# A macaron transformer block on one core: the first attention's scores begun earlier, and given five PSUM banks at the end

## The chip, the cores and the metric

The kernel runs on one core of one Trainium2 chip. The metric is the device time of one execution in microseconds. Three runs of the kernel before gave 1540.47, 1540.61 and 1542.62 us, a median of 1540.61 us. Five engines work side by side, each through its own list of instructions in order: TensorE (PE: matmuls and transposes), VectorE (DVE), ScalarE (ACT), GpSimd (POOL) and SyncE (SP, which issues the transfers). They wait for each other by semaphores. TensorE writes into PSUM, which has eight banks; a bank holds one result of 128 x 512 numbers.

## The reference, cut to what matters

The whole computes, on 2048 tokens of width 128, a chain of residual layers: a mixture-of-experts FFN, an attention (A0), the same FFN again (F0b), a second FFN, a second attention, that FFN again. The change is in A0 alone. With `x` of shape (1, 2048, 128), 16 heads of width 8 and a latent of 64 for each head, it is

```
q_lat = (x @ Wq_down).reshape(b, t, H, L)      # the same for k and v
q = concat([q_lat @ Wq_up_c, rope(q_lat @ Wq_up_e)])
k = concat([k_lat @ Wk_up_c, rope(k_lat @ Wk_up_e)])
scores = einsum('bhqd,bhkd->bhqk', q, k) / sqrt(DH)
scores = where(causal, scores, -inf)
att = softmax(scores)
y = einsum('bhqk,bhkd->bhqd', att, v_lat @ Wv_up)
return y.transpose(...).reshape(b, t, c) @ Wc
```

on the layer-normalised `x`, and its result is added to `x`.

## The kernel before, in words

**Tiling.** The 2048 tokens are 16 tiles of 128, or 4 groups of 512. The 16 heads are worked on in 4 quads of 4 heads. Causal attention leaves 16 x 17 / 2 = 136 blocks of 128 x 128 (queries by keys) for each head; `BLOCKS` is this number, and a block in the schedule stands for all four heads of the quad.

**Two passes.** For each quad the kernel first takes the row maxima (steps `MX`, line 1223 on PE): it multiplies queries by keys into a PSUM bank, and DVE takes the maximum of the bank (line 1350), with the causal mask added where the diagonal is in it (line 1347, then a short read of the accumulator). The negated maxima are put into two more columns of the queries (`MC`, `NM`: DVE, ACT, DVE), the queries are transposed again (`TB`), and POOL makes four copies, one for each head, masked to the head's rows (`MASK`, line 1422). Then come the scores (steps `S`, line 1241 on PE): keys by queries, with the maximum already taken off by the two columns, so that ACT takes the exponential straight from the bank (line 1324) and writes the probabilities `prob`. PE multiplies these with the values (line 1204, `a0_pe_values`) into bank 7. A *unit* is one tile of keys against one group of queries for the four heads: four score matmuls, four exponentials, and the values matmuls of the unit before. On the diagonal POOL zeroes what is over it (`CAUSAL`, line 1412) before the values are taken. At the end of a group ACT copies bank 7 (line 1277), PE transposes it (`TO`), and DVE divides. In the last quad the output product follows (`YT`, `WC`), and the first steps of the next FFN (`P0` to `P4`).

**What sets the order.** `a0_steps` gives each step a number, its *position*, sorts by it, and every engine walks the same list (`a0_walk`) and does what is its own. A quad's maxima take the positions from `base + 4` to `base + 136` (`m_at`), with `base` = 136 times the quad; its scores lie `LAG` = 76 positions later (`s_at`), so they share the time with the next quad's maxima. The first 76 positions of quad 0 hold no scores, and the last 76 of quad 3 no maxima. `RAW` and `BUILD` (ACT, then POOL, lines 1397 and 1400) build the next quad's queries and keys; `TQ` and `TK` transpose them; `KS` (POOL, line 1430) copies the transposed keys for the scores and `VQ` (ACT) picks the quad's values.

**Banks.** The maxima, the transposes, the output product and the `P` steps go round banks 0 to 3: each is given the next of four, and PE waits until the last user of that bank is read (`a0_wait_bank`). The scores go round banks 4 to 6: score number `i` of a quad goes to bank `4 + i % 3`, and PE waits until the exponential three back is done:

```
pe.wait_ge(exp0_done, SS * quad + (i - 2 if i > 2 else 0) + CREDIT)
nc.tensor.matmul(ps[:, 4 + i % 3, jd * P:], keys, queries[:, jd * P:], start=True, stop=True).then_inc(s0_ps, 1)
```

ACT waits besides, before a unit's exponentials, until the values of the unit two before are done, since `prob` has room for two units.

Of the kernel before, what the change touches and what calls it, by code (L numbers as in the profile page):

```python
# [24 lines left out]
ACT = mybir.ActivationFunctionType  # L25
# [3 lines left out]
P = 128  # L29
# [4 lines left out]
GROUPS = TOKENS // GW  # L34
# [5 lines left out]
QUADS = HEADS // 4  # L40
# [4 lines left out]
SCALE0 = DH ** -0.5  # L45
# [19 lines left out]
def program(nc, d, out, layers=LAYERS):  # L65
    ctx = ExitStack()
    with ctx:
# [89 lines left out]
        with ExitStack() as s:  # L157
            prob = sb("prob", [P, 8, GW], F32, s)
# [60 lines left out]
        ps = ctx.enter_context(nc.psum_tensor("ps", [P, 8, GW], F32))  # L219
# [79 lines left out]
        s0_ps = sem("s0_ps")  # L299
        exp0_done = sem("exp0_done")  # L300
# [777 lines left out]
        BLOCKS = TILES * (TILES + 1) // 2  # L1078
        LAG = 76

        def a0_steps():

            steps = []
            before = [0, 10, 36, 78, BLOCKS]
            for quad in range(QUADS):
                base = quad * BLOCKS
                m_at = lambda blocks: base + 4 + blocks * (BLOCKS - 4) / BLOCKS
                s_at = lambda blocks: base + LAG + 0.2 + blocks * (BLOCKS - 4) / BLOCKS
                before_at = lambda blocks: s_at(blocks) - BLOCKS
                add = lambda at, kind, *args: steps.append((at, quad, kind) + args)  # L1090
                item = 0
                for g in range(GROUPS):
# [17 lines left out]
                                done += (k1 - k0) / P / 4  # L1110
                    add(end - 0.01, "MC", g)
                    add(end + 1, "NM", g)
                    tb = (tb - 1, base + LAG - 3.5, base + LAG + 10, tb)[g]
                    add(tb, "TB", g)
                    add(tb + 1.5, "MASK", "TB", g, 0)
                    add(tb + 2.5, "MASK", "TB", g, 1)
# [15 lines left out]
                if quad == QUADS - 1:  # L1132
                    add(s_at(BLOCKS) + 3, "YT", 3)
                    add(s_at(BLOCKS) + 4, "WC", 3)
                    if begun("F0b"):
                        for k, blocks in enumerate((76, 98, 104, None, 114)):
                            if blocks:
                                add(s_at(blocks), "P%d" % k, 0)
                for g in range(GROUPS):
                    add(before_at(before[3] + 16 * (g + 1)) + (2 if g < 3 else 0.1), "VQ", g)  # L1140
                    add(before_at(before[3] + 16 * (g + 1)) + 2 if g < 3 else m_at(before[3]) + 1, "KS", g)
            steps.append((0.5, 0, "MW"))
            steps = sorted(steps, key=lambda s: s[0])

            placed, users = [], []
            for step in steps:
                if step[2] in ("TQ", "TK", "MX", "TB", "TO", "YT", "WC", "P1", "P2", "P4"):
                    placed.append((step, len(users) % 4, users[-4] if len(users) > 3 else None))
                    users.append(step)
                else:  # L1150
                    placed.append((step, None, None))
            return placed
# [5 lines left out]
        def a0_walk(eng, act_on, first, last):  # L1158
            for (at, quad, kind, *args), bank, before_it in a0_order:
                if first <= at < last:  # L1160
                    act_on(eng, quad, kind, args, bank, before_it and (before_it[1], *before_it[2:]))

        MX_CREDIT = 1000
        MXS, SS = 160, 160
# [27 lines left out]
        def a0_pe_values(pe, quad, g, kt):  # L1192
# [12 lines left out]
                                        start=kt == 0, stop=kt == 4 * g + 3)  # L1205
            last.then_inc(pv_ps, 1)

        def a0_pe_step(pe, quad, kind, args, bank, before_it):
            a0_wait_bank(pe, before_it)
            if kind in ("TQ", "TK"):  # L1210
                g, = args
                pe.wait_ge(stack_done, 8 * quad + 2 * g + 2)
# [17 lines left out]
            elif kind == "S":  # L1230
# [6 lines left out]
                for hd in (2 * half, 2 * half + 1):  # L1237
                    i = 4 * u + hd
                    keys, queries = kT_s[:, kt * P:(kt + 1) * P], qT_b[g % 2][hd]
                    pe.wait_ge(exp0_done, SS * quad + (i - 2 if i > 2 else 0) + CREDIT)  # L1240
                    nc.tensor.matmul(ps[:, 4 + i % 3, jd * P:], keys, queries[:, jd * P:], start=True, stop=True).then_inc(s0_ps, 1)  # L1241
                if half and kt:
                    a0_pe_values(pe, quad, g, kt - 1)
                elif half and g:
# [34 lines left out]
        def a0_act_step(act, quad, kind, args, bank, before_it):  # L1279
# [27 lines left out]
            elif kind == "NM":  # L1307
                g, = args
                act.wait_ge(mxc_done, 4 * quad + g + 1)
                nc.scalar.activation(qstack[:, tiles(g), :, QUAD_K], mxm0[:, g % 2, :, :], ACT.Copy, scale=-1.0).then_inc(nm_hi_done, 1)  # L1310
            elif kind == "TB":
                g, = args
                act.wait_ge(tb_ps, 4 * quad + g + 1)
                if not first or g:
                    act.wait_ge(bm_done, 8 * quad + 2 * g)
                nc.scalar.activation(qn_b[:], ps[:, bank, :], ACT.Copy).then_inc(tb_done, 1)
            elif kind == "S":
                g, kt, half = args
                jd, u = a0_jd(g, kt), a0_unit(g, kt)
                act.wait_ge(pv_ps, 40 * quad + u - 1 + RING)  # L1320
                for hd in (2 * half, 2 * half + 1):
                    i = 4 * u + hd
                    act.wait_ge(s0_ps, SS * quad + i + 1)
                    nc.scalar.activation(prob[:, (u % 2) * 4 + hd, jd * P:], ps[:, 4 + i % 3, jd * P:], ACT.Exp, scale=SCALE0).then_inc(exp0_done, 1)  # L1324
                if kt == 0 and g and half:
                    a0_act_values(act, quad, g - 1)
            elif kind == "PVL":
                a0_act_values(act, quad, GROUPS - 1)
            elif kind == "YT":
                g, = args  # L1330
                act.wait_ge(ye_ps, g + 1)
                nc.scalar.activation(qT_m[:, 0, g, :], ps[:, bank, :], ACT.Copy).then_inc(ye_hi_done, 1)
            elif kind == "P1":
                pre_act_xT(act, f0b_n, 0, bank)
            elif kind == "P2":
                route0_act(act, f0b_r)
# [712 lines left out]
```

## Time and profile before

| what | value |
|---|---|
| median of three runs | 1540.61 us |
| profiled execution, its own time | 1535.45 us |
| its span, first to last instruction | 1533.3 us |
| mean granted clock of TensorE | 0.968 |
| A0's maxima, first quad's first | 271.4 us |
| A0's first score | 320.3 us |
| A0's last score | 795.3 us |

The profile is of one execution. Its span is what lies between the first and the last instruction; the execution's own time holds what is around it too, and it is 5.2 us below the median of the runs. Shares of busy time over the whole span are averages over stages with different bounds, so the stages are read one by one. A matmul's end is modelled, so its length includes the way through the array; matmuls that follow each other start much closer together than one is long. The granted clock is a share of full speed (2.4 GHz); 0.50 is the lower of its two levels (1.2 GHz).

### The profile page before, as it was taken

The numbers are of one execution on the slowest core, as the hardware profiler recorded it, in microseconds if no ns is written. First come the engines' busy times: TensorE is split into PE (matmuls) and PEld (weight loads), VectorE is DVE, ScalarE is ACT, GpSimd is POOL, SyncE is SP. The second block draws the span as 40 slices with busy tenths as digits, with TensorE's granted clock in tenths as the row PEclk, the third lists the DMA queues.
The fourth block names the chain that finished last, engine by engine and source line by source line (L and its number), as shares of the span: only waits on it lengthen the run. The fifth ranks groups of instructions, "written<-read, shape, count | busy, mean of one in ns | idle before, by whom it ended". The sixth has DMA issues, their size and how long they took to land.

```text
span 1533.3 us, 21371 instructions
## 1 busy us (share of the span) xinstructions
PE 1414.8 (92%) x7180; PEld 1010.3 (66%) x7180; DVE 1103.4 (72%) x2583; ACT 944.4 (62%) x1635; POOL 418.6 (27%) x536
## 2 busy tenths in 40 slices
PE   4899996899999999999989999988998799988997
PEld 3688884555555555555437888767776589866776
DVE  6656786887777777777416777877788777767775
ACT  3668882157766767766768888745654455445554
POOL 8000002442351441421100000864553000024554
PEclk9999998689999999999999999999999899999999
DMA  6111110000000000000002211032331100022232
GB/s 192 47 42 43 42 41 1 1 1 1 1 1 1 1 1 1 1 1 1 1 0 99 96 45 54 28 111 84 111 111 62 42 15 15 8 83 84 111 111 82
DMA packets 23948, 68.06 MB, mean 44 GB/s; under 512 B 2592, under 2 KB 13088, under 8 KB 19552
## 3 DMA queue, kind: packets, MB, share of 16 engines
q1 hardware_dynamic: 23120, 66.67, 12.6%
q8 instruction: 57, 0.93, 0.2%
q14 instruction: 51, 0.42, 0.1%
q10 hardware_dynamic: 720, 0.04, 0.0%
HBM read 65.26 MB, written 1.44 MB: 44 GB/s over the span
## 4 chain that ended last, share of the span: by engine, by line
PE 68%; DVE 17%; ACT 7%; issue 6%; POOL 2%; DMA 0%; DVEq 0%; ACTq 0%; POOLq 0%; SPq 0%
PE ps L483 12%; PE ps L485 12%; PE ps L484 12%; PE ps L1223 9%; PE ps L1241 9%; PE ps L1204 9%; DVE hs L984 3%; ACT hs_hi L926 3%; DVE hs_lo L957 2%; PE ps L1631 1%; ACT prob L1324 1%; DVE ps L1347 1%; DVE h_lo L776 1%; DVE xn L459 1%; DVE mx L1350 1%
## 5 line engine op out<-in xcount | busy, mean ns | idle before, releaser
L1324 ACT ACTIVATE prob<-ps 128x512 f32<-128x512 f32 (+3 forms) x640 | 299.6, 538 | 130.7 <-PE ps L1241 128.2
L1350 DVE TENSOR_REDUCE mx<-ps 128x1 f32<-128x384 f32 (+2 forms) x384 | 220.0, 602 | 64.2 <-PE ps L1223 64.1
L1223 PE MATMUL ps<-kT_m,qT_m 128*128 128x512 f32 (+3 forms) x640 | 220.3, 425 | 5.5 <-POOL qT_m L1422 1.9
L765 ACT ACTIVATE h<-ps,b1T 128x512 f32<-128x512 f32 x256 | 167.1, 682 | 78.6 <-PE ps L485 63.9
L776 DVE TENSOR_TENSOR h_lo<-h,h_hi 128x1024 fp32r<-128x1024 f32 x128 | 160.6, 1255 | 58.8 <-ACT h_hi L770 58.8
L1223 PEld LDWEIGHTS ps<-kT_m,qT_m 128*128 128x128 f32 x640 | 116.8, 198 | 126.9 <-DVE mx L1350 58.4
L1347 DVE CUSTOM_DVE_ANT_0 ps<-ps,maskw 128x512 f32<-128x512 f32 (+3 forms) x256 | 155.9, 625 | 36.4 <-PE ps L1223 35.9
L957 DVE TENSOR_TENSOR hs_lo<-hs,hs_hi 128x512 fp32r<-128x512 f32 x136 | 113.3, 833 | 75.3 <-ACT hs_hi L926 74.4
L926 ACT ACTIVATE hs_hi<-hs 128x512 fp32r<-128x512 f32 x136 | 85.9, 631 | 124.7 <-DVE hs L984 124.7
L879 POOL TENSOR_TENSOR sgw<-sg,cwb1a 128x512 f32<-128x512 f32 x64 | 85.5, 1337 | 275.9 <-ACT sg L943 269.9
L1204 PE MATMUL ps<-prob,vq 128*32 128x512 f32 (+3 forms) x1280 | 150.1, 541 | 1.4 <-POOL prob L1412 1.2
L770 ACT ACTIVATE h_hi<-h 128x1024 fp32r<-128x1024 f32 x128 | 135.8, 1061 | 4.1
L1241 PE MATMUL ps<-qT_b,xT_hi 128*128 128x512 f32 (+3 forms) x384 | 122.7, 392 | 4.2 <-ACT prob L1324 3.7
L483 PE MATMUL ps<-xT_hi,M 128*128 128x512 f32 x272 | 111.8, 411 | 5.5 <-ACT sg L943 3.1
L483 PE MATMUL ps<-h_hi,W 128*128 128x512 f32 x256 | 102.7, 401 | 11.9 <-DVE h_lo L776 11.9
L485 PE MATMUL ps<-xT_hi,M 128*128 128x512 f32 x272 | 108.2, 398 | 0.0
L483 PE MATMUL ps<-xT_hi,W 128*128 128x512 f32 x256 | 107.4, 419 | 0.8 <-DVE x L1375 0.8
L484 PE MATMUL ps<-xT_lo,M 128*128 128x512 f32 x272 | 107.9, 397 | 0.0
L879 POOL TENSOR_TENSOR sgw<-sg,cwb1b 128x512 f32<-128x512 f32 x64 | 87.5, 1370 | 67.3 <-ACT sg L943 63.2
L485 PE MATMUL ps<-xT_hi,W 128*128 128x512 f32 x256 | 102.5, 400 | 0.0
L484 PE MATMUL ps<-xT_lo,W 128*128 128x512 f32 x256 | 102.3, 400 | 0.0
L484 PE MATMUL ps<-h_lo,W 128*128 128x512 f32 x256 | 100.1, 391 | 0.0
(229 smaller groups left out, 2889.2 us busy)
## 6 DMA issues: line engine op xcount, KB each, us to landing
cwb<-cwd SPq DMA_DIRECT2D x32, 512.0 KB, 3.7
cwb1a<-cwd SPq DMA_DIRECT2D x16, 1024.0 KB, 4.7
cwb1b<-cwd SPq DMA_DIRECT2D x16, 1024.0 KB, 4.6
wraw<-in_W SPq DMA_DIRECT2D x16, 256.0 KB, 3.3
m1raw<-in_m SPq DMA_DIRECT2D x1, 3264.0 KB, 12.8
tabq<-in_rope SPq DMA_DIRECT2D x8, 256.0 KB, 3.0
tabk<-in_rope SPq DMA_DIRECT2D x4, 512.0 KB, 4.1
a0raw<-in_a0down SPq DMA_DIRECT2D x1, 1536.0 KB, 10.4
```

The costliest lines, as they stand in the source:

```text
L483: nc.tensor.matmul(o, w_hi, m_hi, start=start, stop=False)
L484: nc.tensor.matmul(o, w_hi, m_lo, start=False, stop=False)
L485: return nc.tensor.matmul(o, w_lo, m_hi, start=False, stop=stop)
L765: nc.scalar.activation(h[:, c, :], ps[:, c, :], ACT.Gelu, bias=b1T[:, e * CH + c:e * CH + c + 1]).then_inc(h_done, 1)
L776: nc.vector.tensor_tensor(h_lo[:, slot:slot + 2, :], h[:, 2 * pair:2 * pair + 2, :], h_hi[:, slot:slot + 2, :], ALU.subtract).then_inc(h_l ...
L879: nc.gpsimd.tensor_tensor(sgw[:, j % 2, :], sg[:, (j + 1) % 3, :], cwb1[q % 2][:, j % CW1, :], ALU.mult).then_inc(sgw_done, 1)
L1204: last = nc.tensor.matmul(ps[32 * hd:32 * hd + 32, 7, jd * P:], vq[:, kt, 9 * hd:9 * hd + 32], prob[:, (u % 2) * 4 + hd, jd * P:], start=k ...
L1223: nc.tensor.matmul(o, qT_m[:, g % 2, hd, t * P:(t + 1) * P], kT_m[:, k0:k1], start=True, stop=True).then_inc(mx_ps, 1)
L1241: nc.tensor.matmul(ps[:, 4 + i % 3, jd * P:], keys, queries[:, jd * P:], start=True, stop=True).then_inc(s0_ps, 1)
L1324: nc.scalar.activation(prob[:, (u % 2) * 4 + hd, jd * P:], ps[:, 4 + i % 3, jd * P:], ACT.Exp, scale=SCALE0).then_inc(exp0_done, 1)
L1347: nc.vector.tensor_tensor_reduce(out=ps[:, bank, 0:w], in0=ps[:, bank, 0:w], in1=maskw[:, GW - w:], scale=1.0, scalar=NEG, op0=ALU.add, op ...
L1350: nc.vector.tensor_reduce(out=mx0[:, g % 2, t, hd, c:c + 1], in_=ps[:, bank, 0:w], axis=AX.X, op=ALU.max).then_inc(mx_done, 1)
```

## The change

Four things change in A0's written order; no arithmetic changes.

- Quad 0's scores of its first three groups (blocks 0 to 77) get positions from a table `FILL`, linear between its points: block 0 at position 30, block 10 at 54, block 36 at 96, block 78 at 151.9. From block 78 on, and in the other quads, positions are as they were.
- In quad 0 the transposes `TB` of groups 1 to 3 come four positions behind their maxima; groups 1 and 2 were held back until 72.5 and 86 before.
- Quad 0's `KS` and `VQ` get positions of their own (6 + `before[g]` and 8 + `before[g]`, so 6 to 84 and 8 to 86).
- In quad 3 the scores of the last group, from number 96 on, go round five banks, 4, 5, 6, 0 and 1, and from number 99 on PE waits for the exponential five back. From that group's second half step on, all other users take banks 2 and 3 in turn; that half step waits for the last users of banks 0 and 1.

```diff
+        FILL = ((0, 30), (10, 54), (36, 96), (78, 151.9))
+
+        def spread_at(blocks):
+
+            for (b0, p0), (b1, p1) in zip(FILL, FILL[1:]):
+                if blocks < b1:
+                    return p0 + (blocks - b0) * (p1 - p0) / (b1 - b0)
...
-                s_at = lambda blocks: base + LAG + 0.2 + blocks * (BLOCKS - 4) / BLOCKS
-                before_at = lambda blocks: s_at(blocks) - BLOCKS
+                s_at = lambda blocks: spread_at(blocks) if quad == 0 and blocks < before[3] else base + LAG + 0.2 + blocks * (BLOCKS - 4) / BLOCKS
+                before_at = lambda blocks: base - BLOCKS + LAG + 0.2 + blocks * (BLOCKS - 4) / BLOCKS
...
-                    tb = (tb - 1, base + LAG - 3.5, base + LAG + 10, tb)[g]
+                    tb = (tb - 1, base + LAG - 3.5, base + LAG + 10, tb)[g] if quad else (tb - 1, tb, tb, tb)[g]
...
-                for g in range(GROUPS):
+                for g in range(GROUPS if quad else 0):
...
+            for g in range(GROUPS):
+                steps.append((5 + before[g] + 3, 0, "VQ", g))
+                steps.append((5 + before[g] + 1, 0, "KS", g))
...
-            placed, users = [], []
+            placed, held, turn, narrow = [], {}, 0, False
             for step in steps:
                 if step[2] in ("TQ", "TK", "MX", "TB", "TO", "YT", "WC", "P1", "P2", "P4"):
-                    placed.append((step, len(users) % 4, users[-4] if len(users) > 3 else None))
-                    users.append(step)
+                    bank = 2 + turn % 2 if narrow else turn % 4
+                    placed.append((step, bank, held.get(bank)))
+                    held[bank] = step
+                    turn += 1
+                elif step[1:6] == (QUADS - 1, "S", GROUPS - 1, 0, 1):
+                    placed.append((step, None, (held[0], held[1])))
+                    narrow = True
...
+        S_BANKS = (4, 5, 6, 0, 1)
+        LAST_S = 96
+
+        def a0_s_bank(quad, i):
+
+            return 4 + i % 3 if quad < QUADS - 1 or i < LAST_S else S_BANKS[(i - LAST_S) % 5]
...
-                    pe.wait_ge(exp0_done, SS * quad + (i - 2 if i > 2 else 0) + CREDIT)
-                    nc.tensor.matmul(ps[:, 4 + i % 3, jd * P:], keys, queries[:, jd * P:], start=True, stop=True).then_inc(s0_ps, 1)
+                    apart = 4 if quad == QUADS - 1 and i >= LAST_S + 3 else 2
+                    pe.wait_ge(exp0_done, SS * quad + (i - apart if i > 2 else 0) + CREDIT)
+                    nc.tensor.matmul(ps[:, a0_s_bank(quad, i), jd * P:], keys, queries[:, jd * P:], start=True, stop=True).then_inc(s0_ps, 1)
...
-                    nc.scalar.activation(prob[:, (u % 2) * 4 + hd, jd * P:], ps[:, 4 + i % 3, jd * P:], ACT.Exp, scale=SCALE0).then_inc(exp0_done, 1)
+                    nc.scalar.activation(prob[:, (u % 2) * 4 + hd, jd * P:], ps[:, a0_s_bank(quad, i), jd * P:], ACT.Exp, scale=SCALE0).then_inc(exp0_done, 1)
```

## Rows read from the trace of the kernel before

**Rows 1.** The page, busy us (share of the span) and instructions of each engine.

```profile
PE 1414.8 (92%) x7180; PEld 1010.3 (66%) x7180; DVE 1103.4 (72%) x2583; ACT 944.4 (62%) x1635; POOL 418.6 (27%) x536
```

**Rows 2.** Windows: stretch in us, its length, busy us (instructions) by engine, granted clock.

```profile
core 0: us, PE busy (x) PEld busy (x) DVE busy (x) ACT busy (x) POOL busy (x), PEclk, DMA share, GB/s
291.00:320.30 29.30, 28.19 (x71) 16.20 (x70) 28.58 (x76) 3.49 (x9) 6.52 (x11) 0.64 0.00 1
...
442.80:564.60 121.80, 120.33 (x706) 66.74 (x705) 92.27 (x241) 84.57 (x188) 41.84 (x77) 1.00 0.00 1
753.10:790.10 37.00, 34.14 (x201) 15.26 (x197) 8.13 (x35) 28.54 (x56) 0.50 (x1) 1.00 0.01 1
```

**Rows 3.** Timeline of DVE, maxima stage: start us, length, operation, count, [idle before].

```profile
301.55 1.01 DVE L1350 TENSOR_REDUCE mx<-ps 128x1 f32<-128x384 f32 x2
...
302.48 0.55 DVE L1347 CUSTOM_DVE_ANT_0 ps<-ps,maskw 128x384 f32<-128x384 f32 x1
```

**Rows 4.** Timeline of PE at positions 30 and 151.9, quad 1's and 2's first scores.

```profile
290.34 1.50 PE L1223 MATMUL ps<-kT_m,qT_m 128*128 128x384 f32 x3
...
389.88 0.73 PE L1241 MATMUL ps<-qT_b,xT_hi 128*128 128x512 f32 x2
...
442.76 0.63 PE L1241 MATMUL ps<-xT_lo,xT_hi 128*128 128x512 f32 x2
...
564.56 0.63 PE L1241 MATMUL ps<-xT_lo,xT_hi 128*128 128x512 f32 x2
```

**Rows 5.** Timeline of quad 3's last group: extra work of PE, a unit, a diagonal unit.

```profile
767.78 0.60 PE L470 MATMUL ps<-identf,xn 128*128 128x128 f32 x4
...
772.54 0.27 PE L483 MATMUL ps<-gate_hi,xT_hi 128*128 128x8 f32 x1
...
773.90 0.95 PE L1241 MATMUL ps<-qT_b,xT_hi 128*128 128x512 f32 x3
...
787.42 0.96 PE L1241 MATMUL ps<-qT_b,xT_hi 128*128 128x512 f32 x3
788.01 2.06 ACT L1324 ACTIVATE prob<-ps 128x512 f32<-128x512 f32 x4 [0.61 <-PE ps L1241]
...
788.66 0.50 PE L1241 MATMUL ps<-qT_b,xT_hi 128*128 128x512 f32 x1 [0.28 <-ACT prob L1324]
...
789.09 1.07 PE L1204 MATMUL ps<-prob,vq 128*32 128x512 f32 x8
...
790.09 0.79 PE L1241 MATMUL ps<-qT_b,xT_hi 128*128 128x384 f32 x3
...
793.02 1.24 ACT L1324 ACTIVATE prob<-ps 128x256 f32<-128x256 f32 x4 [0.76 <-PE ps L1241]
```

**Rows 6.** Timeline of ACT: the table load ahead of the first exponential.

```profile
320.81 1.28 ACT L1324 ACT_TABLE_LOAD   x1 [0.86 <-PE ps L1241]
```

**Rows 7.** Timeline of POOL: a causal mask, a key copy, a build, four head masks.

```profile
324.24 0.64 POOL L1412 TENSOR_SCALAR_AFFINE_SELECT prob<-prob 128x512 f32<-128x512 f32 x1 [0.57 <-ACT prob L1324]
324.86 0.62 POOL L1430 TENSOR_SCALAR xT_hi<-kT_m 128x512 fp32r<-128x512 f32 x1
325.45 0.56 POOL L1397 TENSOR_SCALAR qstack<-xn 128x128 fp32r<-128x128 f32 x2
...
327.14 0.46 POOL L1400 TENSOR_TENSOR kstack<-xn,kstack 128x128 fp32r<-128x128 f32 x1
...
333.16 2.71 POOL L1422 TENSOR_SCALAR xT_lo<-qn_b,headmask 128x512 fp32r<-128x512 f32 x4 [1.14 <-ACT qn_b L1316]
```

**Rows 8.** Windows cut where the granted clock changes, columns as in rows 2.

```profile
291.50:298.30 6.80, 5.69 (x17) 2.57 (x16) 6.77 (x20) 1.46 (x5) 4.47 (x7) 1.00 0.01 2
298.30:318.40 20.10, 20.10 (x44) 11.89 (x45) 20.10 (x53) 0.60 (x1) 1.11 (x2) 0.50 0.00 0
318.40:330.00 11.60, 9.93 (x53) 5.75 (x51) 8.87 (x22) 8.53 (x21) 9.39 (x20) 0.98 0.00 1
```

More of the change, by code:

```diff
@@ L1160, in a0_walk @@
                 if first <= at < last:
-                    act_on(eng, quad, kind, args, bank, before_it and (before_it[1], *before_it[2:]))
+                    act_on(eng, quad, kind, args, bank, before_it and (before_it if kind == "S" else (before_it[1], *before_it[2:])))
         MX_CREDIT = 1000
@@ L1206, in a0_pe_values @@
             last.then_inc(pv_ps, 1)
+        S_BANKS = (4, 5, 6, 0, 1)
+        LAST_S = 96
+        def a0_s_bank(quad, i):
+            return 4 + i % 3 if quad < QUADS - 1 or i < LAST_S else S_BANKS[(i - LAST_S) % 5]
         def a0_pe_step(pe, quad, kind, args, bank, before_it):
-            a0_wait_bank(pe, before_it)
+            if kind != "S":
+                a0_wait_bank(pe, before_it)
+            elif before_it:
+                for _, of_quad, *user in before_it:
+                    a0_wait_bank(pe, (of_quad, *user))
             if kind in ("TQ", "TK"):
```

## The prediction

> **What bounds the kernel now.** I read the page first: TensorE (PE) is busy 92% of the span [rows 1]. That is an average, so I cut the first attention (A0) into stages with the view by windows [rows 2]. Its four quads are one written schedule; I call a number of that schedule a position. The reader is to see three regimes.
>
> *Maxima alone*, from 270 to 320 us. From 291.0 to 320.3 VectorE (DVE) is busy 28.58 of 29.30 us, ScalarE (ACT) 3.49, and TensorE's clock is granted at 0.64 of full speed [rows 2]. A trio of maxima (two plain, one masked) fills DVE without a hole [rows 3]. DVE is the bound, and PE has room.
>
> *Maxima and scores together.* From quad 1's first score (442.76) to quad 2's (564.56) are 121.80 us for 136 positions, 0.896 us per position [rows 4]; in that window PE is busy 120.33 of 121.80 us, DVE 92.27 and ACT 84.57 [rows 2]. PE is the bound.
>
> *Scores alone*, from 753.1 to 790.1 us: ACT is busy 28.54 of 37.00 us and DVE 8.13 [rows 2]. A full unit (four score matmuls, four exponentials, the values of the unit before) repeats every 2.67 us: 787.42 to 790.09 [rows 5]. ACT's four exponentials take 2.06 us and then ACT idles 0.61 us, since PE is in the values matmuls (789.09 to 790.09) and only then writes scores again; PE in turn idles 0.28 us at the fourth score, whose bank is still being read. Neither engine is full: the ring of three banks is the bound.
>
> **Part 1, quad 0's scores spread from position 30 on.** No work is added or dropped. Position 30 lies between the 39th and the 40th maximum, that is between the first and the second of the run of three that PE starts at 290.34, so at 290.8 us [rows 4]; position 151.9, from which old and new order agree, is quad 0's score of the last group at 389.88 [rows 4]. So 99.1 us stand for 122 positions, with 78 of quad 0's 136 blocks of scores in them both before and after.
>
> What PE needs for them: at full load a position with one block of scores costs 0.896 us, so 122 positions with 122 blocks would cost 109.3 us. 44 blocks are missing. One block costs PE at least 0.48 us (a quarter of a unit of 1.00 us of values and four scores at (0.96 - 0.50)/2 = 0.23 us each) and at most 2.67/4 = 0.668 us [rows 5]. That leaves 109.3 - 44 x 0.48 = 88.2 us or 109.3 - 44 x 0.668 = 79.9 us. I take 0.57, near the middle, since the diagonal units are dearer than the full ones: 84.2 us. DVE needs 28.58/46 = 0.62 us per position over the 46 positions from 30 to 76 [rows 2], 76 us in all, so it is no bound over the whole stretch. It is one in positions 30 to 54, where only 10 blocks of scores stand beside 24 of maxima: PE there needs 24 x 0.896 - 14 x 0.57 = 13.5 us, DVE 14.9, and the old schedule took about 0.65 x 24 = 15.4. I put 15.4 there: 84.2 + 1.9 = 86.1 us.
>
> Three things that the old order hid come on top.
> - The table load for the exponential (1.28 us) stood at 320.81, in front of the same first scores [rows 6]. It moves with them; PE's fourth score waits for it. Position 30 has DVE's queue of up to four filled banks as cover, so I count 0.5 us; without the cover, 1.3.
> - GpSimd (POOL). Four masks take 2.71 us, a causal mask 0.64, one build of the next quad 2.15 (325.45 to 327.60) [rows 7]. The masks of group 2's queries (position 33) now stand behind the causal mask of the first unit, which waits for its four exponentials: group 2's maxima (position 39) come about 1 us late. At 81 to 95 three builds (6.5 us), one set of masks (2.7), a copy of keys (0.6) and four causal masks (2.6) are 12.4 us in 14 positions of 0.7 us = 9.8 us. So the causal masks of units (1,5) and (1,6) come late, and PE, which runs in order, stands before their values with the next maxima queued behind; these are what DVE waits for. 12.4 - 9.8 = 2.6 us. In the old order the same builds stood beside the diagonal of group 0, so part of it is in the 0.57 already: between 0 and 3.6 us for both places, I take 2.5.
> - The clock. In the maxima stage it is at 2.4 GHz from 291.5 to 298.3, and at 1.2 GHz for the 20.1 us after that [rows 8]; in the scores-alone stage, where PE has work of 1.92 in 2.67 us, 72%, it stays at 1.00 [rows 2, 5]. Positions 30 to 54 hold at most ((0.896 - 0.48) x 24 + 0.48 x 10)/15.4, 96%, but in lumps: a unit of scores every 6 positions on average and maxima alone between. If the scores there run cold once or twice, 5 us of score work doubles in part: 0 to 9.3 us (worked out below), I take 2.4.
>
> Sum: 86.1 + 0.5 + 2.5 + 2.4 = 91.5 us against 99.1, a gain of 7.6 us; the ends are 99.1 - 79.9 - 1.9 = 17 us and, with a block at 0.48 and all three at their upper ends, 99.1 - (88.2 + 1.9 + 1.3 + 3.6 + 9.3) = -5 us. The moves of group 1's and 2's transposes for the scores (to directly behind their maxima) and of the key copies and value copies cost nothing: they go from POOL and ACT time at 318 to 330 us to a stretch in which POOL is busy 6.52 and ACT 3.49 of 29.3 us [rows 2].
>
> The Trainium skill (TensorE: Matmul & The Clock Gate, "A second HAM failure mode: psum-queue depth-cycling") tells of a kernel that goes round PSUM banks with short idle gaps between groups of matmuls, and whose clock swings between its levels for that. The trace shows such a swing [rows 8]; by that rule positions 30 to 54 stay slow and the third rival below is what comes.
>
> **Part 2, five banks for the last group's scores.** Scores 96 to 159 of quad 3 go round five banks, and the other users keep two. A score then waits for the exponential five back instead of three, so all four of the next unit can stand ready when PE enters the values. What is late next is ACT: 2.06 us per full unit. PE needs 1.92 and is second. 13 full units are 13 x 2.06 = 26.8 us; with all else that it does there ACT is busy 28.54 us [rows 2]. PE's own extra work there is an output product and the router's logits (772.54 to 773.90, 1.36 us, twelve small matmuls each) and four sets of transposes of 0.35 (767.78 to 768.13, where the next scores start) to 0.45, some 4.4 us [rows 5]. Its lumps of up to 1.4 us stand against a lead of two scores, so I add 2.9 us of ACT waits: 31.4 us against 37.0, a gain of 5.6. If PE's extras hit at full length it is 4.1; with none, 8.5. In the three diagonal units ACT's idle time (0.76 us before 793.02 [rows 5]) goes in part, but there the values wait for POOL's mask and the second buffer of probabilities: 0.4 us. The first score on the taken banks waits for two former users, the second transpose and output product; they stand 4 to 10 positions earlier in the order and their reader, DVE, is nearly idle, so that wait is free. Two banks for the rest: each is asked for again only after one other user, several us later; free. Part 2: 6.0 us, between 0 and 9.
>
> The same page (section "HAM oscillation — how this bites in real kernels") reports of one kernel that more PSUM buffering brought no further gain. Taken as a rule, part 2 is zero and the sum is 7.6 us alone. The 0.61 us of ACT's idle time in every unit [rows 5] speaks against it here.
>
> **Sum.** 7.6 + 6.0 = 13.6 us. The profiled execution took 1535.45 us (its span is 1533.3, the rest lies around it), so it would be 1521.9; the median of the runs is 1540.61, 5.2 us above the profiled one, and the forecast is made from it: 1527.0 us.
>
> **The rivals.**
> - *The spread gains nothing, the banks do.* DVE-bound positions with PE stalls for exponentials between them eat what PE gains. For it: DVE and PE needs lie within 10% of each other from 54 to 96, and in mixed stages neither reaches its own bound (a unit of scores and values is 1.92 us of 4 x 0.896 = 3.58). Against it: the formula takes its price from that mixed stage. 1540.6 - 6.0 = 1534.6 us.
> - *The banks gain nothing, the spread does.* An exponential also waits for the values of the unit two before, so the chain values, exponential, values could keep 2.67 us. Against it: the values of the unit two before end a whole unit earlier. 1540.6 - 7.6 = 1533.0 us.
> - *Slower: the clock stays at 1.2 GHz in the thin stretch.* PE's share of each block doubles: positions 30 to 54 cost 24 x 0.326 x 2 + 10 x 0.57 x 2 = 27.1 us (0.326 is 0.896 - 0.57) instead of the 17.8 that I give them (15.4 + 2.4), 9.3 us more, and each further position 0.326 x 2 + 0.62 x 1.14 less the 0.73 that I give, 0.63 us. It decides the sign when it lasts to about position 61; at position 66 it is 9.3 + 7.6 = 16.9 us, 1543.9 us. For it: the 20 us at 0.50 [rows 8]. Against it: PE, slow, would be without any gap, and the stretch from 318.4 on, with scores beside maxima, is at 0.98 [rows 8].
> - *The change does not reach the end time*: what is gained is given back at the hand-over to the second FFN. Against it: at the tail the last chain runs values, copy, transpose, product and shifts as a whole. 1540 us.
>
> **How the numbers follow.** This measurement tells no less than 0.2%, about 3.1 us, from no change. Chances: forecast 0.66 (its own range 1519 to 1533), the spread without gain 0.13, the banks without gain 0.09, the slow clock 0.06 (0.05 of it beyond 0.2%), nothing reaches the end 0.06. Faster by over 0.2% (below 1537.5) holds the first three: 0.88; within, 0.07; slower, 0.05. The range goes to 1517 below, since the block price of 0.668 and a full part 2 reach there, and to 1537 above, to take in both half-gains.
>
> **What would show it.** Right: the first score at about 292 us with a table load before it; quad 0's last group beginning about 7 to 8 us earlier than 389.88; 0.98 or more of clock from position 54 on; units of 2.1 us in quad 3's last group and ACT idle under 0.2 us between them; quads 1 and 2 still 121.8 us. Wrong: causal masks ending PE's waits for more than 4 us in quad 0; the clock at 0.50 beyond 310 us; units still near 2.67 us.

## The result, and the profile after

The changed kernel took 1527.22 us (median of 4 runs, 1525.61 to 1528.15), the kernel before in the same series 1540.65 (4 runs, 1540.47 to 1542.62): a ratio of 0.9909, interval 0.9892 to 0.9926. The forecast was 1527.0. The agreement is closer than the reasons behind it deserve: the two terms of the sum were 7.6 and 6.0 us, and they measure 5.5 and 5.5 (below).

The engines' line of the page after, to be read beside [rows 1]:

```profile
PE 1407.7 (92%) x7180; PEld 1006.7 (66%) x7180; DVE 1104.0 (72%) x2583; ACT 943.7 (62%) x1635; POOL 418.3 (27%) x536
```

Each engine has as many instructions as before, so all that moves is idle time and clock. The execution with this profile took 1527.63 us (span 1525.5), 7.8 us less than the profiled one of before, though the medians lie 13.4 apart. The stages say why. I cut A0 at starts of PE instructions, so that each stage begins and ends with the same work in every kernel. A runs from the 40th maximum to the 70th (positions 30 to 54), B from there to the 118th maximum (54 to 96), C from there to quad 0's first score of its last group (96 to 152). The last two columns are quad 3's last group: its 13 full units, and the diagonal units up to the last score.

| us | first maximum at | to the 40th | A | B | C | quad 1's period | full units | diagonal | last score to end |
|---|---|---|---|---|---|---|---|---|---|
| before | 271.43 | 19.38 | 15.42 | 34.01 | 49.64 | 121.80 | 37.01 | 5.23 | 737.97 |
| after | 275.27 | 19.38 | 18.40 | 32.40 | 42.78 | 121.71 | 32.61 | 4.14 | 737.57 |

Positions 30 to 152 went from 99.07 to 93.58 us, a gain of 5.49. Quad 3's last group went from 42.23 to 36.75, a gain of 5.48. Ahead of A0, where both kernels are the same, this execution after happened to be 3.84 us later than the one before; that is what hides part of the gain in the two spans. From A0's first maximum to its last score the time fell by 11.24 us (523.89 to 512.65).

The view by windows, after, cut at A, B, C, quad 1's period and the full units (columns as in [rows 2]):

```profile
294.60:313.10 18.50, 15.47 (x80) 8.99 (x80) 16.32 (x45) 8.61 (x22) 8.50 (x13) 1.00 0.01 1
313.10:345.40 32.30, 29.97 (x161) 16.16 (x160) 28.42 (x69) 17.97 (x41) 14.18 (x31) 1.00 0.00 1
345.40:388.20 42.80, 41.63 (x230) 22.43 (x230) 35.81 (x97) 26.48 (x57) 11.43 (x21) 1.00 0.01 1
441.00:562.70 121.70, 120.25 (x705) 66.69 (x704) 92.20 (x241) 84.58 (x188) 41.64 (x77) 1.00 0.00 1
751.10:784.00 32.90, 31.81 (x201) 15.15 (x198) 8.03 (x35) 28.10 (x56) 0.62 (x1) 1.00 0.00 1
```

The same view before, for A, B and C (290.8 to 389.8):

```profile
290.80:306.20 15.40, 14.29 (x35) 7.50 (x34) 15.37 (x44) 1.98 (x6) 4.47 (x7) 0.72 0.01 2
306.20:340.20 34.00, 32.33 (x145) 18.98 (x145) 28.79 (x69) 17.18 (x39) 17.02 (x35) 0.81 0.00 1
340.20:389.80 49.60, 49.22 (x292) 26.98 (x291) 36.89 (x98) 34.22 (x77) 14.51 (x26) 1.00 0.00 1
```

Three things are to be seen. The granted clock after is 1.00 in all five stages; before it was 0.72 and 0.81 in A and B. PE has 80 matmuls in A instead of 35, and 230 in C instead of 292: that is the spread. And in A and B neither DVE nor PE fills the window: in B PE is busy 29.97 and DVE 28.42 of 32.30 us, where DVE had filled all of A before. Something else ends waits there. The timeline after shows what (start, length, operation, count, and in brackets the idle time before it with the releaser that the profile names):

```profile
294.67 1.28 ACT L1352 ACT_TABLE_LOAD   x1
...
296.61 0.50 PE L1269 MATMUL ps<-xT_lo,xT_hi 128*128 128x512 f32 x1 [0.89 <-ACT prob L1352]
...
297.81 0.70 DVE L1375 CUSTOM_DVE_ANT_0 ps<-ps,maskw 128x512 f32<-128x512 f32 x1 [1.26 <-PE ps L1250]
298.10 0.64 POOL L1440 TENSOR_SCALAR_AFFINE_SELECT prob<-prob 128x512 f32<-128x512 f32 x1 [7.83 <-ACT prob L1352]
298.72 2.69 POOL L1450 TENSOR_SCALAR qT_m<-qn_a,headmask 128x512 fp32r<-128x512 f32 x4
...
301.52 0.41 PE L1250 MATMUL ps<-kT_m,qT_m 128*128 128x384 f32 x1 [1.18 <-DVE mx L1375]
...
338.08 2.70 POOL L1450 TENSOR_SCALAR xT_lo<-qn_b,headmask 128x512 fp32r<-128x512 f32 x4
340.74 0.63 POOL L1440 TENSOR_SCALAR_AFFINE_SELECT prob<-prob 128x512 f32<-128x512 f32 x1
341.43 0.85 PE L1220 MATMUL ps<-prob,vq 128*32 128x384 f32 x8 [1.28 <-POOL prob L1440]
342.68 1.62 DVE L1378 TENSOR_REDUCE mx<-ps 128x1 f32<-128x384 f32 x3 [1.32 <-PE ps L1250]
```

PE stood 0.89 us at its fourth score behind the table load, and DVE ran dry for 1.26 us soon after. PE stood 1.18 us at 301.52; the profile puts that down to a maximum on DVE, but what ends just before is POOL's set of masks (298.72 + 2.69 = 301.41), which had itself waited for a causal mask that waited for the late exponentials. At 341.43 PE stood 1.28 us for a causal mask that had queued on POOL behind another set of masks, and DVE idled 1.32 us for it.

In quad 3's last group PE and ACT now run like this:

```profile
754.46 0.63 PE L1280 MATMUL ps<-identf,oT 128*128 128x128 f32 x4 [1.09 <-ACT oT L1305]
...
767.21 1.19 PE L1269 MATMUL ps<-qT_b,xT_hi 128*128 128x512 f32 x4
...
768.33 1.06 PE L1220 MATMUL ps<-prob,vq 128*32 128x512 f32 x8
...
770.68 1.17 PE L1269 MATMUL ps<-qT_b,xT_hi 128*128 128x512 f32 x4
...
771.31 0.23 ACT L518 ACTIVATE r_ex<-r_g 128x32 f32<-128x32 f32 x1 [1.44 <-DVE r_g L513]
...
777.44 1.19 PE L1269 MATMUL ps<-qT_b,xT_hi 128*128 128x512 f32 x4
778.03 7.92 ACT L1352 ACTIVATE prob<-ps 128x512 f32<-128x512 f32 x16 [0.48 <-PE ps L1269]
778.56 1.07 PE L1220 MATMUL ps<-prob,vq 128*32 128x512 f32 x8
779.56 1.19 PE L1269 MATMUL ps<-qT_b,xT_hi 128*128 128x512 f32 x4
```

From 777.44 to 779.56 a unit takes 2.12 us, against 2.67 in [rows 5]; four scores stand in one run with no idle time before them, and ACT does sixteen exponentials without a hole. PE has no hole in such a unit either: the scores at 777.44, the values at 778.56 and the next scores at 779.56 follow each other without idle time. Over the full units PE is now busy 31.81 of 32.90 us in the window above, and ACT 28.10; the one idle time of PE that the profile lists there is the 1.09 us at 754.46, in front of the transposes that wait for ACT's copy of bank 7. So PE is the bound of the full units now. The unit with the router's logits in it (scores at 767.21, values at 768.33, next scores only at 770.68) still takes 3.47 us, and ACT idles 1.44 us in it.

### The profile page after: what moved, and what is told of

The parts are those of the page before. It is cut to its first block, busy times and chain, and to the rows that moved or that the text cites. A ratio compares the mean times of both kernels' runs of the same rounds, so it can differ in the third digit from the quotient of the medians.

```text
span 1525.5 us, 21372 instructions
## 1 busy us (share of the span) xinstructions
PE 1407.7 (92%) x7180; PEld 1006.7 (66%) x7180; DVE 1104.0 (72%) x2583; ACT 943.7 (62%) x1635; POOL 418.3 (27%) x536
## 3 DMA queue, kind: packets, MB, share of 16 engines
HBM read 65.26 MB, written 1.44 MB: 44 GB/s over the span
## 4 chain that ended last, share of the span: by engine, by line
PE 66%; DVE 18%; ACT 7%; issue 6%; POOL 2%; DMA 0%; DVEq 0%; ACTq 0%; POOLq 0%
PE ps L483 13%; PE ps L485 12%; PE ps L484 12%; PE ps L1250 8%; PE ps L1220 8%; PE ps L1269 8%; DVE hs L984 3%; ACT hs_hi L926 3%; DVE hs_lo L957 2%; ACT prob L1352 1%; PE ps L1659 1%; DVE ps L1375 1%; DVE h_lo L776 1%; DVE mx L1378 1%; DVE xn L459 1%
## 5 line engine op out<-in xcount | busy, mean ns | idle before, releaser
L1250 PE MATMUL ps<-kT_m,qT_m 128*128 128x512 f32 (+3 forms) x640 | 211.5, 408 | 7.4 <-DVE mx L1375 2.9
L1250 PEld LDWEIGHTS ps<-kT_m,qT_m 128*128 128x128 f32 x640 | 112.1, 191 | 127.8 <-DVE mx L1378 56.4
L1269 PE MATMUL ps<-qT_b,xT_hi 128*128 128x512 f32 (+3 forms) x384 | 118.9, 387 | 1.1 <-ACT prob L1352 0.6
```

Source lines behind the costliest of these rows:

```text
L1250: nc.tensor.matmul(o, qT_m[:, g % 2, hd, t * P:(t + 1) * P], kT_m[:, k0:k1], start=True, stop=True).then_inc(mx_ps, 1)
L1269: nc.tensor.matmul(ps[:, a0_s_bank(quad, i), jd * P:], keys, queries[:, jd * P:], start=True, stop=True).then_inc(s0_ps, 1)
```

## The experiments

Theory: the two parts act in separate places and add up; the spread fell short of 7.6 us by waits on POOL and for the table load and by DVE's own length, and the banks by PE's extra work in lumps. Rivals: the gain is mostly the clock; the parts share one gain; the fifth bank is what counts. Each kernel is the changed one with the edit shown. The stages of all runs, as above (30 to 152 is A + B + C). Experiments 5 to 8 have one run each (1529.58, 1527.28, 1529.80 and 1537.98 us, the kernel before beside them 1538.34) and are read by their stages alone:

| us | first maximum at | 30 to 152 | A | B | C | quad 3's last group | last score to end |
|---|---|---|---|---|---|---|---|
| spread only | 272.58 | 93.58 | 18.38 | 32.43 | 42.76 | 42.21 | 738.76 |
| banks only | 274.97 | 98.77 | 15.65 | 33.48 | 49.65 | 36.74 | 739.54 |
| builds later | 273.16 | 91.95 | 18.43 | 30.74 | 42.79 | 36.74 | 739.07 |
| four banks | 274.87 | 93.70 | 18.44 | 32.44 | 42.81 | 36.86 | 740.61 |
| table early | 271.91 | 93.89 | 18.65 | 32.44 | 42.80 | 36.77 | 742.53 |
| masks first | 275.15 | 92.84 | 17.65 | 32.40 | 42.79 | 36.75 | 737.95 |
| thinner | 270.78 | 96.25 | 17.04 | 30.24 | 48.97 | 36.75 | 740.66 |
| before again | 272.14 | 99.09 | 15.42 | 34.03 | 49.64 | 42.22 | 739.86 |
| after again | 275.18 | 93.66 | 18.41 | 32.44 | 42.81 | 36.75 | 740.52 |
| three mended | 276.14 | 90.05 | 16.48 | 30.75 | 42.83 | 36.77 | 737.72 |
| four banks from 80 | 275.08 | 90.05 | 16.49 | 30.75 | 42.82 | 36.77 | 738.91 |

**1. Spread alone.** The last group keeps three banks.

```diff
-                elif step[1:6] == (QUADS - 1, "S", GROUPS - 1, 0, 1):
+                elif False:
-        LAST_S = 96
+        LAST_S = 1000
```

> The change with its second part undone: quad 0's scores are spread, the last group's scores keep three banks. Theory (the two parts are in different stages and add up): quad 0's stretch from its 40th maximum to the last group's first score 93.6 us as in the changed kernel, quad 3's last group back at 42.2 us from first to last score, time 5.5 to 7.6 us below before, 1533 to 1535. Rival (the gain of the medians is mostly the tail, and the spread only moves waits): within 3 us of before, 1538 or more.

Measured: 1536.33 us against 1542.33 for the kernel before on that chip, ratio 0.9966 (0.9952 to 0.9981). Positions 30 to 152 took 93.58 us, as in the changed kernel, and the last group 42.21, as before. The spread alone is worth 5.49 us of its stage.

**2. Banks alone.** The old schedule (`s_at`, `tb`, `KS`, `VQ` as they were), five banks at the end.

```diff
-... spread_at(blocks) if quad == 0 and blocks < before[3] else base + LAG + 0.2 ...
+... base + LAG + 0.2 ...
-... [g] if quad else (tb - 1, tb, tb, tb)[g]
+... [g]
-                for g in range(GROUPS if quad else 0):
+                for g in range(GROUPS):
-            for g in range(GROUPS):
-                steps.append((5 + before[g] + 3, 0, "VQ", g))
-                steps.append((5 + before[g] + 1, 0, "KS", g))
```

> The change with its first part undone: quad 0 as before, five banks for the last group. Theory: quad 0's stretch 99.1 us, the last group 36.8 us from first to last score, 5.5 to 6 us below before, about 1535. Rival: the five banks gain only when ACT has less to do elsewhere, or the gain is handed back where the next FFN begins: 1538 or more.

Measured: 1534.34 us, ratio 0.9953 (0.9939 to 0.9967). The last group took 36.74 us, as in the changed kernel; 30 to 152 took 98.77, 0.30 less than before, though the order there is that of before. Each part alone has its own gain to within 0.3 us of its stage, and none of the other, so the rival that they share one gain falls.

**3. The next quad's three builds later**, at positions 98, 104 and 110 instead of 80, 84 and 88, out of the stretch with two sets of POOL's work.

```diff
-... base - 56 + 4 * g) if g < 3
+... base - 38 + 6 * g if quad == 1 else base - 56 + 4 * g) if g < 3
```

> The changed kernel, with quad 1's RAW and BUILD of groups 0 to 2 moved from positions 80, 84, 88 to 98, 104, 110, behind group 1's causal masks. Theory (POOL's pile-up holds up the causal masks of units (1,5) and (1,6), for which PE waited 1.28 and 0.27 us and DVE 1.32): these waits go, 1.5 to 2.5 us off the changed kernel's 1527.2, so 1525 to 1526. Rival (PE and DVE are both full there, and the wait only takes the place of another): no change, 1527.

Measured: B fell from 32.40 to 30.74 us, 1.66 less; no other stage moved. 1527.16 us, ratio 0.9917 (0.9889 to 0.9946), which the time of the whole does not tell from the change (0.9909, and 0.9940 in a later series). POOL's timeline in this kernel, and PE's at the same values matmuls as 341.43 above:

```profile
333.28 2.71 POOL L1450 TENSOR_SCALAR xT_lo<-qn_b,headmask 128x512 fp32r<-128x512 f32 x4 [0.58 <-ACT qn_b L1344]
335.94 0.64 POOL L1440 TENSOR_SCALAR_AFFINE_SELECT prob<-prob 128x512 f32<-128x512 f32 x1
...
338.03 0.85 PE L1220 MATMUL ps<-prob,vq 128*32 128x384 f32 x8
```

The masks begin as soon as ACT has the queries for them, the causal mask ends 1.45 us before PE needs it, and PE's wait is gone.

**4. Four banks instead of five**, and three for the other users.

```diff
-                    bank = 2 + turn % 2 if narrow else turn % 4
+                    bank = 1 + turn % 3 if narrow else turn % 4
-                    placed.append((step, None, (held[0], held[1])))
+                    placed.append((step, None, (held[0],)))
-        S_BANKS = (4, 5, 6, 0, 1)
+        S_BANKS = (4, 5, 6, 0)
-... S_BANKS[(i - LAST_S) % 5]
+... S_BANKS[(i - LAST_S) % 4]
-                    apart = 4 if quad == QUADS - 1 and i >= LAST_S + 3 else 2
+                    apart = 3 if quad == QUADS - 1 and i >= LAST_S + 3 else 2
```

> The changed kernel with four banks for the last group's scores instead of five (4, 5, 6, 0; the others keep three). Theory (what counts is that three scores stand ready when PE enters the values, 1.55 us of ACT work against 1.00 us of values): plain units stay near 2.1 us, units with extra work of PE get 0.3 to 0.5 us longer, the last group 37.5 to 38.5 us, time 1528 to 1529. Rival (a whole unit must stand ready): plain units 2.3 to 2.4 us, 40 us, 1530 or more.

Measured: 36.86 us for the last group against 36.75; 1531.32 us, ratio 0.9933 (0.9909 to 0.9957). A unit, by PE's scores:

```profile
777.37 1.20 PE L1269 MATMUL ps<-qT_b,xT_hi 128*128 128x512 f32 x4
...
779.49 1.20 PE L1269 MATMUL ps<-qT_b,xT_hi 128*128 128x512 f32 x4
```

It is the same 2.12 us, and the units with extra work of PE are no longer than in the change (3.85, 2.56, 3.47, 2.56, 3.49 and 2.56 us), so neither the theory's 37.5 to 38.5 us nor the rival's 40 came. Against the 42.21 us of experiment 1 the fourth bank brings the gain; the fifth, together with one bank less for the other users, 0.1 us.

**5. The table load early.** ACT takes one exponential of 128x32 into a scratch tile at position 20.5.

```diff
+        tscr = sb("tscr", [P, 32])
...
+            steps.append((20.5, 0, "XT"))
...
+            elif kind == "XT":
+                nc.scalar.activation(tscr[:]..., raw[:, 0, :, 0, 0, :], ACT.Exp)
```

> The changed kernel plus one exponential of 32 numbers on ACT at position 20.5, whose result nobody uses; so the table load of 1.28 us lies in ACT's idle time before the first score. Theory (the load in front of the first score held PE for 0.89 us at the fourth score and DVE for 1.26 us): the stretch of positions 30 to 54 falls from 18.4 us to 17.1 to 17.6. Rival (group 2's maxima wait for POOL's masks behind the causal mask of the first unit, and the load only moves when that chain starts): the masks come 1.3 us earlier as well, 16.5 to 17.0 us. A second rival: the time is lost to PE and DVE taking turns, 18.3 us as before.

Measured (one run): A took 18.65 us, no less than 18.40. The load was gone from in front of the first scores, and group 2's first maximum (the 49th) came 5.74 us behind the 40th instead of 6.86, a gain of 1.12. What came behind it took that back, as the timeline and a window (columns as above) show:

```profile
297.04 0.42 PE L1252 MATMUL ps<-kT_m,qT_m 128*128 128x384 f32 x1 [1.21 <-DVE mx L1382]
...
301.49 1.02 DVE L1382 TENSOR_REDUCE mx<-ps 128x1 f32<-128x384 f32 x2 [2.01 <-PE ps L1252]
```

```profile
297.70:300.50 2.80, 2.80 (x13) 1.20 (x12) 1.75 (x6) 1.86 (x5) 0.57 (x1) 0.50 0.04 9
```

PE stood 1.21 us for the same masks on POOL, about as long as in the change (1.18). Right behind, the clock was at 1.2 GHz through this window of 2.80 us, where the change has 1.00, and DVE ran dry for 2.01 us. From the 49th maximum to the 70th it took 12.91 us instead of 11.54, 1.37 more. So what the table load gave, the stretch at the lower clock took. Why the clock fell here and not behind the same wait in the change, no run shows.

**6. The masks ahead of the first causal mask**: the causal mask of unit 0 goes to position 34.5, behind group 2's masks.

```diff
-  add(at + 0.49 * min(4, 4 * g + 4 - kt), "CAUSAL", g, kt)
+  add(34.5 if (quad, g, kt) == (0, 0, 0) else at + 0.49 * min(4, 4 * g + 4 - kt), "CAUSAL", g, kt)
```

> The changed kernel with the causal mask of quad 0's first unit moved from position 31.96 to 34.5, behind the four head masks of group 2's queries. Theory (the masks waited for that unit's exponentials, and the first maximum of group 2 for the masks, 1.18 us by PE's wait): positions 30 to 54 fall from 18.4 to 17.2 to 17.7 us. Rival (DVE had its four banks full meanwhile, and loses nothing by that wait): 18.3 us or more.

Measured (one run): A fell from 18.40 to 17.65 us, and no other stage moved. POOL's timeline, and PE's at the 48th and 49th maximum:

```profile
294.62 2.70 POOL L1450 TENSOR_SCALAR qT_m<-qn_a,headmask 128x512 fp32r<-128x512 f32 x4 [4.47 <-ACT qn_a L1334]
...
297.98 0.64 POOL L1440 TENSOR_SCALAR_AFFINE_SELECT prob<-prob 128x512 f32<-128x512 f32 x1 [0.66 <-ACT prob L1352]
...
299.72 0.98 PE L1250 MATMUL ps<-kT_m,qT_m 128*128 128x512 f32 x2 [0.16 <-DVE mx L1375]
```

The masks end at 297.32 instead of 301.41, with no edit to DVE's work at all, and PE takes group 2's first maximum, the second of the two at 299.72, without a wait. So the 1.18 us that the profile put down to DVE were POOL's. The 49th maximum comes 1.14 us earlier; 0.39 of it is lost again up to the 70th.

**7. The scores thinner at the start**: ten blocks by position 76 and 36 by 110.

```diff
-        FILL = ((0, 30), (10, 54), (36, 96), (78, 151.9))
+        FILL = ((0, 30), (10, 76), (36, 110), (78, 151.9))
```

> The changed kernel with the first 10 blocks of scores spread over positions 30 to 76 instead of 30 to 54, and the next 26 to position 110. It asks what keeps the clock at 2.4 GHz in the thin stretch. Theory (scores among the maxima keep PE's work above what the maxima alone are, but not by much): with 10 blocks over 46 positions the clock falls to 1.2 GHz for a part of 30 to 76, as before the change; the whole stretch to position 151.9 94 to 97 us against 93.6. Rival (any score work keeps it up): 1.00 throughout and 92 to 94 us.

Measured (one run): 30 to 152 took 96.25 us, 2.7 more than the change: A and B are shorter (17.04, 30.24), C is 48.97. Two windows of it:

```profile
297.90:301.60 3.70, 3.70 (x12) 2.61 (x12) 3.67 (x13) 0.47 (x2) 0.31 (x1) 0.56 0.02 4
311.60:314.50 2.90, 2.90 (x11) 1.94 (x15) 2.90 (x8) 1.20 (x4) 0.00 (x0) 0.50 0.00 0
```

With fewer scores the clock does fall to 1.2 GHz between them, twice. The prediction's third rival, the clock staying low in the thin stretch, has its mechanism; the change lies on the other side of it. That the gain itself is mostly the clock does not follow: in the kernel before, DVE was busy all 20.10 us of the stretch at 1.2 GHz [rows 8], so a faster PE alone had nothing to shorten there.

**8 and 9. The kernel before and the changed kernel, each once more, unedited.** They test how far a stage repeats.

> The kernel before, unchanged, for a second profile. Theory (the stages of A0 repeat to 0.2 us, and what scatters is the time before A0's first maximum and after its last score): 19.4, 99.1, 121.8 and 42.2 us for the four stages again, the first maximum anywhere from 271 to 276 us. Rival (the stage lengths scatter as the whole does, by 3 to 9 us): a stage off by more than 1 us.

> The changed kernel, unchanged, beside the two below and more runs of the kernel before. Theory (the stages of A0 give 5.5 + 5.5 = 11.0 us, and the 13.4 us of the first medians held 2.4 us of scatter): 9.5 to 12.5 us below before with many runs. Rival (something outside A0 gains as well): 13 us or more again.

Measured: the stages repeat to 0.1 us (99.09 and 93.66 for 30 to 152, 42.22 and 36.75 for the last group). The whole does not. The changed kernel took 1532.24 us on this chip (7 runs, 1522.64 to 1536.47) against 1541.61 (12 runs, 1536.94 to 1545.79), ratio 0.9940 (0.9914 to 0.9965): 9.4 us, where the first series gave 13.4. In the profiled executions of all kernels the first maximum lies between 270.8 and 276.1 us, and the end 737.6 to 742.5 us behind the last score. That scatter is outside what the change touches; 11.0 us, the sum of the two stages, lies inside the second interval (5.4 to 13.3 us below before) and 0.4 us short of the first (11.4 to 16.6).

**10. Edits 3, 5 and 6 together.**

> The changed kernel with three edits: quad 1's builds later, the head masks of group 2 before the first causal mask, and the table loaded early. Theory (each removes a wait of its own: 1.6 us and 0.75 us were seen alone; the early table gave nothing alone because PE then idled before the masks and its clock fell): quad 0's stretch 89.5 to 90.5 us, positions 30 to 54 16.4 to 17.0 us at a clock of 1.00, 3 to 4 us below the changed kernel. Rival (the clock falls in the thin stretch as soon as nothing holds the maxima up): 91 us or more with a granted clock of 0.50 somewhere in it.

Measured: 1524.58 us (5 runs, 1521.75 to 1525.29), ratio 0.9882 (0.9863 to 0.9901), faster than the change beside it on the same chip by 7.7 us of the medians. 30 to 152 took 90.05 us, 3.6 less; the rest stands in no stage. A and B by windows:

```profile
295.50:312.00 16.50, 15.37 (x79) 8.86 (x78) 16.11 (x45) 7.54 (x20) 8.52 (x13) 1.00 0.01 1
312.00:342.80 30.80, 30.01 (x162) 16.26 (x161) 28.40 (x69) 17.21 (x39) 8.51 (x13) 1.00 0.00 1
```

In A DVE is busy 16.11 of 16.50 us: it is the bound again, with the scores now beside it. In B PE is busy 30.01 and DVE 28.40 of 30.80: little is left. The table load, of which nothing reached the end of A in experiment 5, is worth 1.17 us once the masks come first (17.65 to 16.48), with the clock at 1.00.

**11. As 10, with four banks from score 80 on**, three for the other users, and the router's logits half a unit later.

```diff
-        S_BANKS = (4, 5, 6, 0, 1)
-        LAST_S = 96
+        S_BANKS = (6, 4, 5, 0)
+        LAST_S = 80
...
-                        for k, blocks in enumerate((76, 98, 104, None, 114)):
+                        for k, blocks in enumerate((76, 98, 106, None, 114)):
```

> The kernel of the run before this one, and besides four banks for quad 3's scores from number 80 on (the diagonal units of group 2) instead of five from 96 on, and the router's logits between the two halves of a unit of scores instead of at its border. Theory (the fifth bank was worth 0.1 us; a lump of PE's work at a border stands while ACT has 1.5 us of scores, half a unit later ACT has more): last group 36.0 us instead of 36.8, group 2's last units 1 us shorter. Rival (PE is full there with the output product): 0.3 us or less in all.

Measured: 1524.16 us (5 runs, 1522.12 to 1524.95), ratio 0.9883 (0.9864 to 0.9902), not to be told from 10. The last eight units of quad 3's third group took 22.05 us against 23.1, so the banks help there too, by about 1 us. The last group stayed at 36.77: the logits between other matmuls still make one long unit (3.46 us), only another one. So of the two halves of the theory one held: where PE is the bound, a lump of its work costs its length wherever it stands.

## Why the prediction was right, and where not

- *The spread, 7.6 us forecast, 5.5 measured.* By its own terms: C was 42.2 and is 42.78, right. B was 28.5 (42 x 0.896 - 16 x 0.57 by the prediction's formula) plus about 1.5 of POOL's queue, and is 32.40. The queue is real and its size was right: 1.66 us by experiment 3. The step that failed is the 28.5. It came from a price for PE, 0.57 a block, and I dismissed DVE with 0.62 us per position, a price from the stretch up to position 76. DVE's busy time in B is 28.42 us after and was 28.79 before, for 42 positions, 0.68 each. So 28.5 left DVE no hole at all in a stretch where PE had nearly as much to do. With the queue gone, B takes 30.75. For PE itself the price was too low as well: it is busy 30.01 us there (experiment 10). DVE's need could have been read from the window of before over B itself.
- *A, 15.4 + 0.5 + 1.0 + 2.4 = 19.3 forecast (1.0 being the late masks), 18.40 measured.* The sum is near, its terms are not. DVE needs 16.1 there, not 14.9 to 15.4: between its own starts on the 40th and the 70th maximum it was busy 16.02 us before as well, and between PE's starts 15.37 only because it fell one more maximum behind. The late masks cost 0.75 (experiment 6). The table load was given 0.5 for DVE's cover, and costs 1.17 (6 against 10; 1.12 up to the 49th maximum in 5): the cover did not hold, since DVE idled 1.26 us behind it. The clock was given 2.4 and cost nothing: 1.00 throughout. 16.48 + 0.75 + 1.17 = 18.40.
- *The clock.* The Trainium skill (TensorE: Matmul & The Clock Gate, "A second HAM failure mode: psum-queue depth-cycling") would have A swing between the levels. In the change it does not (1.00 in A and B); in experiments 5 and 7 it does (0.50 to 0.56). So the swing comes near this schedule but not in it. My price of 0.896 us is from a stretch at 1.00, so the sum took for granted that the clock in A and B would rise from 0.72 and 0.81, but for the 2.4 us. What the rise gave is not separated by a run.
- *The banks, 6.0 us forecast, 5.5 measured.* That the ring of three was the bound is right, and so is the unit's length (2.12 us for a forecast 2.1), but for another reason: the step that failed is "what is late next is ACT", with 1.92 us for PE as second. PE goes through a calm unit without idle time in 2.12, against ACT's 2.06; the 1.92 counts every score at 0.23 and leaves out the change from scores to values and back (1.12 us from the first score to the values, 777.44 to 778.56, against 4 x 0.23). So PE's extra work hits at its full length, however many scores stand ready. I gave it 2.9 us of waits on top of ACT's busy 28.54 (31.4), and the full units took 32.61. Six units with extra work in them took 3.84, 2.57, 3.48, 2.56, 3.48 and 2.55 us, 5.8 more than six calm ones, and 1.09 of that is PE's wait for ACT's copy of bank 7, which was in no term. It lies in the second unit of the group; the first two take 5.31 us as before (2.03 + 3.28, now 1.47 + 3.84). All in all that is a gain of 4.4, near the bound of 4.1 that I gave for extras at full length. The diagonal units gave 1.1 instead of 0.4, and so made good part of it.
- *More banks bring nothing*, which the Trainium skill (TensorE: Matmul & The Clock Gate, "HAM oscillation — how this bites in real kernels") reports of one kernel, taken as a rule: the last group shows 5.5 us for more banks, so here the measurement decides against it. For the fifth bank alone it is nearly so: 0.1 us.
- *The rivals.* Neither half without gain (experiments 1 and 2, each interval below 1); nothing seen to be given back at the hand-over (737.57 us from the last score to the end against 737.97, where that time scatters up to 742.5); quad 1 unchanged (121.71 against 121.80).
- *The signs.* Of those named, the units of 2.1 us, the clock and quad 1's period came, and of those of being wrong none (causal masks ended 1.7 us of PE's waits between 294.2 and 388.2, not 4). The first score stood at 294.19, 18.9 us behind the first maximum, where 292 would have been 20.6, and the table load behind it, at 294.67. Quad 0's last group begins 5.5 us earlier counted from the first maximum, not 7 to 8, which was the sign of the error. ACT's idle time between units is nil in calm units and 1.44 us in the one with the logits.
- *The median.* The two errors, 2.1 and 0.5 us, make 11.0 against 13.6. The first series showed 13.4, the second 9.4. That the first fell on the forecast is luck: what it holds beyond the stages is put down to the scatter ahead of A0 and behind it, and is not shown apart.

## What to carry to other kernels

When work is moved beside an engine that is the bound, take that engine's price from the very stretch that the work goes to, and give a stretch in which two engines each need over nine tenths more than the longer of the two (B took 30.75 us, with PE busy 30.01 and DVE 28.40). Where the removal of a wait seems to give nothing, cut the stage right behind the wait: in experiment 5 the 1.12 us were gained, and then lost to a lower clock. A deeper ring pays until one of its engines has no idle time left (four banks here, as many as a unit has scores; whether that number is the reason was not tested). To price that engine, take the distance from unit to unit with the changes between kinds of work in it; its other work then counts in full.

## What the runs showed of the hardware that was not expected

- TensorE's clock was at 1.00 through A with PE busy 15.47 of 18.50 us in short lumps, with an idle time of 1.18 us among them, and was at 0.50 in nearly the same schedule behind an idle time of 1.21 us (experiment 5).
- PE's calm unit of four scores and the values takes 2.12 us without idle time, where four scores at 0.23 and 1.00 of values add up to 1.92: going from scores to values and back costs about 0.2 us.
- A wait that the profile gives to DVE (1.18 us at 301.52) was POOL's: with the masks ahead of the causal mask it was gone (experiment 6), and the masks ended 0.11 us before PE went on.
- Stages in the midst of one and the same kernel repeat to 0.1 us (with the same order in another kernel, experiment 2, to 0.3), while the time ahead of them differs by 5.4 us and the time behind by 5.0 between executions. A stage cut at the same instructions tells apart what the time of the whole does not.
